# Laying 100,000 edges out on 128 partitions instead of 125 in the setup of a four-layer graph network

## The diff under test

The edges stand on 128 partitions and 784 columns: 781 whole columns, a column with the 32 edges that are left over, and two unused ones. The slot work goes in seven chunks of 112 columns, the buffers hold 14 columns, and the scatter takes a bounds check, by which the records of the empty places of the last column (slot `SKIP`) are dropped. The lines that only carry the loads of `node` and `wt` in two pieces are kept below.

```diff
-EP, EC = 125, 800
+EP, EC = 128, 784
+WHOLE = E // EP
+SPILL = E - EP * WHOLE
...
-SC = 16
-CHUNKS = 5
+SC = 14
+CHUNKS = 7
+NO_NODE = 63 * P
 CH = EC // CHUNKS
 CR = CH // (2 * SC)
...
-                attr_v = a["edge_attr_64"].rearrange("(p c) w -> p c w", c=EC)
+                attr_v = a["edge_attr_64"][0:EP * WHOLE].rearrange("(p c) w -> p c w", c=WHOLE)
+                spill_set = sem("spill_set")
...
-                        sp.dma_start(node[0][:, :], a["dst"].rearrange("(p c) -> p c", c=EC)).then_inc(nodes_in, 16)
-                        sp.dma_start(node[1][:, :], a["src"].rearrange("(p c) -> p c", c=EC)).then_inc(nodes_in, 16)
-                        sp.dma_start(wt, a["edge_weight"].rearrange("(p c) -> p c", c=EC)).then_inc(edges_in, 16)
+                        for q, v in enumerate(("dst", "src")):
+                            sp.dma_start(node[q][:, 0:WHOLE], by_edge(a[v])).then_inc(nodes_in, 16)
+                        sp.dma_start(wt[:, 0:WHOLE], by_edge(a["edge_weight"])).then_inc(edges_in, 16)
+                        sp.wait_ge(spill_set, 3)
+                        for q, v in enumerate(("dst", "src")):
+                            sp.dma_start(node[q][0:SPILL, WHOLE:WHOLE + 1], spilled(a[v])).then_inc(nodes_in, 16)
+                        sp.dma_start(wt[0:SPILL, WHOLE:WHOLE + 1], spilled(a["edge_weight"])).then_inc(edges_in, 16)
...
+                                if h and isinstance(i, int) and i:
+                                    at = WHOLE - (EC - SC)
+                                    sp.dma_start(rec[h][:, 0:at, 0:EA], attr_v[:, EC - SC:WHOLE, :]).then_inc(attr_in[h], 16)
+                                    sp.dma_start(rec[h][0:SPILL, at, 0:EA],
+                                                 a["edge_attr_64"][EP * WHOLE:E]).then_inc(attr_in[h], 16)
+                                else:
+                                    sp.dma_start(rec[h][:, :, 0:EA],
+                                                 attr_v[:, bass.ds((2 * i + h) * SC, SC), :]).then_inc(attr_in[h], 16)
...
+                        def scatter(i, h, dmas, columns):
+                            pool.wait_ge(attr_in[h], i * 16 + 16 * dmas)
+                            pool.sem_inc(tick, 1)
+                            pool.wait_ge(meta_in[h], i * 2 + 2)
+                            pool.sem_inc(tick, 1)
+                            for j in range(columns):
+                                pool.indirect_dma_start(rec_d, bass.IndirectOffsetOnAxis(ap=ixs[h][:, j:j + 1], axis=0),
+                                                        rec[h][:, j, :], None, bounds_check=SLOTS - 1, oob_is_err=False) \
+                                    .then_inc(scattered[h], 16)
+
+                        last, unused = EC // (2 * SC) - 1, EC - WHOLE - 1
+                        with pool.Fori(0, last) as i:
                             for h in range(2):
-                                ...
-                                for j in range(SC):
-                                    pool.indirect_dma_start(rec_d, bass.IndirectOffsetOnAxis(ap=ixs[h][:, j:j + 1], axis=0),
-                                                            rec[h][:, j, :], None).then_inc(scattered[h], 16)
+                                scatter(i, h, 1, SC)
+                        scatter(last, 0, 1, SC)
+                        scatter(last, 1, 2, SC - unused)
...
+                        for q in range(2):
+                            v.memset(node[q][:, WHOLE:EC], NO_NODE).then_inc(spill_set, 1)
+                        v.memset(wt[:, WHOLE:EC], 0.0).then_inc(spill_set, 1)
-                        dve.wait_ge(nodes_in, 32)
+                        dve.wait_ge(nodes_in, 64)
...
+                        st.then(v.memset(slots[:, 0, WHOLE + 1:EC], float(SKIP)))
+                        for part in (slice(SPILL, 64), slice(64, P)):
+                            st.then(v.memset(slots[part, 0, WHOLE:WHOLE + 1], float(SKIP)))
```

More of the change, by code:

```diff
@@ L277, in setup, with by_edge, spilled @@
                                      "msgs_padded"))
-                attr_v = a["edge_attr_64"].rearrange("(p c) w -> p c w", c=EC)
+                attr_v = a["edge_attr_64"][0:EP * WHOLE].rearrange("(p c) w -> p c w", c=WHOLE)
+                spill_set = sem("spill_set")
+                def by_edge(v):
+                    return v[0:EP * WHOLE].rearrange("(p c) -> p c", c=WHOLE)
+                def spilled(v):
+                    return v[EP * WHOLE:E].rearrange("(p a) -> p a", a=1)
                 nodes_in = sem("nodes_in")
@@ L340, in body @@
                                     sp.wait_ge(scattered[h], i * (16 * SC))
-                                sp.dma_start(rec[h][:, :, 0:EA],
-                                             attr_v[:, bass.ds((2 * i + h) * SC, SC), :]).then_inc(attr_in[h], 16)
-                        looped(sp, scatter_rounds, body)
+                                if h and isinstance(i, int) and i:
[6 more added lines that the diff above has]
+                                                 attr_v[:, bass.ds((2 * i + h) * SC, SC), :]).then_inc(attr_in[h], 16)
+                        body(0, True)
+                        with sp.Fori(1, scatter_rounds - 1) as i:
+                            body(i, False)
+                        body(scatter_rounds - 1, False)
                         pad_messages(0, part)
@@ L401, in _ @@
                         pool.wait_ge(filled, 16)
-                        with pool.Fori(0, EC // (2 * SC)) as i:
-                            for h in range(2):
[L404 to L407, removed]
-                                for j in range(SC):
-                                    pool.indirect_dma_start(rec_d, bass.IndirectOffsetOnAxis(ap=ixs[h][:, j:j + 1], axis=0),
-                                                            rec[h][:, j, :], None).then_inc(scattered[h], 16)
+                        def scatter(i, h, dmas, columns):
[9 more added lines that the diff above has]
+                        with pool.Fori(0, last) as i:
+                            for h in range(2):
+                                scatter(i, h, 1, SC)
+                        scatter(last, 0, 1, SC)
+                        scatter(last, 1, 2, SC - unused)
                         for h in range(2):
-                            pool.wait_ge(scattered[h], 16 * SC * (EC // (2 * SC)))
+                            pool.wait_ge(scattered[h], 16 * (SC * (last + 1) - (unused if h else 0)))
                     @block.tensor
@@ L559, in _ @@
                         st.then(v.memset(slots, 0.0))
-                        dve.wait_ge(edges_in, 16 * 5)
+                        st.then(v.memset(slots[:, 0, WHOLE + 1:EC], float(SKIP)))
+                        for part in (slice(SPILL, 64), slice(64, P)):
+                            st.then(v.memset(slots[part, 0, WHOLE:WHOLE + 1], float(SKIP)))
+                        dve.wait_ge(edges_in, 16 * 6)
                         st.then(v.tensor_scalar(fscale, wf1, 2.0 / CUTOFF, None, ALU.mult))
```

## The computation

```python
edge_index = jnp.stack([src, dst])
h = jnp.maximum(_layernorm(x, axis=-1), 0.0)
x = x + _L0_gnn_ref(h, edge_index, edge_weight, edge_weight1, ...)   # messages = x[col] * fsum(edge_weight); segment_sum
h = jnp.maximum(_layernorm(x, axis=-1), 0.0)
x = x + _L1_gnn_ref(h, edge_index, ...)                              # two rounds of attention, one head
h = jnp.maximum(_layernorm(x, axis=-1), 0.0)
x = x + _L2_gnn_ref(h, edge_index, edge_attr_64, ...)                # messages from x[src] and edge_attr_64
h = jnp.maximum(_layernorm(x, axis=-1), 0.0)
x = x + _L3_gnn_ref(h, edge_index, ...)                              # attention with eight heads
```

## Where the time went without the edit

| what | value |
| --- | --- |
| time, median of 3 runs | 7855.23 us (7854.47 to 7868.76) |
| profiled execution, its own time | 7849.15 us |
| span of the profile | 7847.1 us |
| GpSimd busy | 5484.3 us (70%) |
| VectorE busy | 3031.3 us (39%) |
| TensorE busy | 3358.7 us (43%) |
| scatters of setup (line 409) | 800, first start 267.2 us, last start 1499.5 us |
| scatters of the first layer (line 1231) | 832, first start 1522.0 us, last start 2693.4 us |
| padding of the messages | 26 transfers of 2112.0 KB |

### Profiler output for the unedited kernel

How to read it: one execution, slowest core, us unless ns; L and a number is a source line. 1 busy time by engine, 2 the same in 40 slices (tenths; PEclk the granted TensorE clock), 3 DMA queues, 4 the chain that set the end, 5 groups by cost and what they waited for, 6 DMA issues and landing times. The chain is left out here.

```text
span 7847.1 us, 86403 instructions
## 1 busy us (share of the span) xinstructions
PE 3358.7 (43%) x17325; PEld 2980.5 (38%) x17326; DVE 3031.3 (39%) x9623; ACT 1682.6 (21%) x4060; POOL 5484.3 (70%) x5252
## 2 busy tenths in 40 slices
PE   3100000144444485444442444443777775444443
PEld 1000000144444474444442444442666664444443
DVE  9888201122222365222225222225232235444444
ACT  3100000111111384222222222223222223100000
POOL 2688777777777773777774777773777771777775
PEclk9555555566666697555555655555777777556656
DMA  6132333344444462444443444443444442444444
GB/s 216 47 88 76 90 100 91 113 143 142 143 141 144 138 212 60 132 131 133 130 132 51 132 130 133 130 133 61 136 135 136 133 135 14 131 131 131 130 131 95
DMA packets 519984, 943.40 MB, mean 120 GB/s; under 512 B 221340, under 2 KB 257668, under 8 KB 519784
## 3 DMA queue, kind: packets, MB, share of 16 engines
q1 hardware_dynamic: 348392, 637.41, 24.3%
q0 software_dynamic: 171520, 305.19, 18.2%
HBM read 673.90 MB, written 270.82 MB: 120 GB/s over the span
## 5 line engine op out<-in xcount | busy, mean ns | idle before, releaser
L1323 POOL DMA_INDIRECT edge_buf<-node_table,ixr x1664 | 1610.6, 968 | 584.4 <-issue 506.5
L1323 POOL DMA_INDIRECT Y<-node_table,ixr x1664 | 1584.6, 952 | 507.1 <-issue 507.1
L409 POOL DMA_INDIRECT edge_records<-edge_buf x800 | 990.0, 1238 | 252.6 <-issue 248.1
L1231 POOL DMA_INDIRECT layer_messages<-edge_buf,ixr x832 | 908.5, 1092 | 285.2 <-issue 263.3
L1053 PE MATMUL bank<-edge_buf,Y 128*128 128x129 f32 (+2 forms) x3744 | 818.8, 405 | 215.0 <-ACT edge_buf L1467 105.9
L1481 PE MATMUL bank<-adc,turned_buf 128*128 x2496 | 341.0, 193 | 1299.9 <-DVE z L1439 855.5
L1053 PE MATMUL bank<-Y 128*128 128x129 f32 (+1 forms) x3328 | 766.8, 421 | 248.6 <-ACT Y L1467 130.5
L1053 PEld LDWEIGHTS bank<-edge_buf,Y 128*128 128x128 f32 x3744 | 757.7, 306 | 243.7 <-issue 120.1
L1433 DVE TENSOR_REDUCE pk<-bank 128x16 f32<-128x48 f32 (+1 forms) x312 | 101.3, 325 | 1882.1 <-DMA edge_buf<-node_table,ixr 952.0
L1053 PEld LDWEIGHTS bank<-Y 128*128 128x128 f32 x3328 | 712.3, 322 | 272.2 <-issue 219.8
L1481 PEld LDWEIGHTS bank<-adc,turned_buf 128*128 128x128 bf16 x2496 | 256.1, 103 | 1442.2 <-issue 1386.6
(11 more groups left out here) (276 smaller groups left out, 5175.7 us busy)
## 6 DMA issues: line engine op xcount, KB each, us to landing
Y<-onehots SPq DMA_DIRECT2D x416, 512.0 KB, 3.8
turned_buf<-onehots_turned SPq DMA_DIRECT2D x312, 256.0 KB
edge_buf<-edge_records SPq DMA_DIRECT2D x208, 288.0 KB
layer_messages<-ACC SPq DMA_DIRECT2D x26, 2112.0 KB
onehots<-Y SPq DMA_DIRECT2D x104, 512.0 KB, 2.7
XI<-layer_messages SPq DMA_DIRECT2D x78, 528.0 KB, 3.6
edge_records<-H SPq DMA_DIRECT2D x1, 29952.0 KB
onehots_turned<-turned_buf SPq DMA_DIRECT2D x104, 256.0 KB
```

The source lines that it names most:

```text
L409: pool.indirect_dma_start(rec_d, bass.IndirectOffsetOnAxis(ap=ixs[h][:, j:j + 1], axis=0), rec[h][:, j, :], None).then_inc(scattered[h], 16)
L1231: pool.indirect_dma_start(msg_d, bass.IndirectOffsetOnAxis(ap=ixr[h][:, j:j + 1], axis=0), rows[h][:, j, 0:MW], None, bounds_check=SLOTS - ...
L1323: pool.indirect_dma_start(ring[q][:, j, 0:w], None, table, bass.IndirectOffsetOnAxis(ap=ixr[q][:, j:j + 1], axis=0)).then_inc(rows_in[q], 16)
```

## Timing with the edit

The kernel now needs 2.7% less time.

The changed kernel takes 7641.62 us (median of four runs, 7636.29 to 7654.14) against 7856.05 us before (also four runs): a ratio of 0.9726, 95% interval 0.9711 to 0.9742, or 214 us less. The profiled execution took 7654.14 us at a span of 7652.4 us, the longest of the four, so stages are compared by their times from the start of the span and not by the whole span.

What follows compares the result with a forecast made beforehand. GpSimd's issue of indirect DMAs was taken as the bound: 187 us less on scatters, 205 with the earlier start, against 2 us for loads and 5 us for the tail, makes 198 us less: 7,660 us, range 7,635 to 7,705.

Steps and rivals of the forecast that it cites:

- GpSimd's issue of scatters bounds the stage: Scatter stage of setup: GpSimd's issue of indirect DMAs is the bound; a later chunk takes VectorE some 120 us against 153 us of scatters.
- The lower price belongs to the count of records: Changed scatters should run at a pitch of about 1.27 us, as the next stage's with 128 records, instead of 1.49.
- an odd count: Reason given for the 1.49 us pitch of a 125-record scatter: the odd count of records, not the record's length.
- The rival, a price by record with a dearer bounds check and 7,910 us: Scatters take 1.32 + 0.30 us, 782 some 100 us more, ending near 7,910 us; slower by over 0.2% had chance 0.05.
- 1,046 us of scatters, 187 us less: Scatter stretch of setup: 525 scatters at 1.37 us and 257 at 1.27, where 800 take 1,233 us before.
- The excess beside VectorE: While VectorE computes slots, each scatter's pitch was put 0.10 us above 1.27 us.
- An earlier start by 18 us: Start of setup's scatters: chunk 0 ends about 18 us earlier, with VectorE's rounds at 4.4 to 4.6 us instead of 5.18.
- The 2 us that I added for the second set of loads: Start of setup: a cost of 2 us for the second set of edge loads.
- A tail of 5 us from the padding that is left over: End of setup: 23 blocks of message padding remain, 36 us against 33 us for the last 26 scatters; 5 us added.
- the 36 us that I gave it: End of setup: time for the left-over padding, 12.1 MB at 335 GB/s.
- 209 for 198: The 198 is the forecast sum: 198 us less, with later stages doing the same work.

## Afterwards

### Why the prediction was right

The main cause of the 214 us is the price of one scatter on GpSimd: 0.97 us busy with 128 records, 1.19 us with 125. Sending 128 records from the old layout, three of them dropped by the bounds check, took 7696.96 us against 7854.36 us, 157 us of the gain, with layout, chunks and buffers as before. The bounds check by itself, on 125 records, was worth 14 us, so that some 143 us are the count's. The new layout ends setup another 51 us earlier (1297.18 for 1347.78 us): it has 18 scatters fewer, a slightly lower pitch and an earlier start, against a longer tail.

- *GpSimd's issue of scatters bounds the stage, before and after.* Right, up to the last scatter. After the change GpSimd waited 9.8 us for edge attributes among 782 scatters; the rest of its idle time is its own 0.30 us behind each. VectorE's slot work never held it up.
- *The lower price belongs to the count of records, read from the next stage's scatter of 128 rows at 0.97 us.* Right for the price, but the reason given, an odd count, isn't the rule: 124 records cost more than 125. The forecast came out because a count of 128 had been measured. With counts from 128 to 32 side by side, 127 records cost 2.59 us, 125 1.20, 124 1.33, 126 1.03 and 120 1.00: what counts is the number of records in a share when the count is cut by its largest divisor up to 16, at about 0.0134 us a record on 0.89 us. For 125 that divisor is 5 and a share 25 records; for 128 it is 16 and 8. The Trainium skill states this divisor as the number of DMA engines that a transfer is put on (DMA: Bandwidth & Descriptors, section Why a DMA increments its semaphore by 16 and not by 1); the times here agree with its order, but for the medians of 60 and 32 records.
- *The rival, a price by record with a dearer bounds check and 7,910 us.* It fell. The bounds check alone left a scatter of 125 records at 1.19 us and the time at 0.9983 of before, and 112 records of the old layout took 0.94 us, not 1.07.
- *1,046 us of scatters, 187 us less.* Measured 1039.2 us, 194.3 us less. In that, count and bounds check together are 156 us, by the same stretch with 128 records from the old layout (1077.4 us); the check alone shortened it by some 9 us. The 38 us from there are the 18 scatters fewer, some 24 us at 1.35 us, and a pitch that is lower by 0.018 us, 14 us in all, which no run explains. The excess beside VectorE that I put at 0.10 us on 1.27 us was 0.08 us, and behind it 0.04 us of excess was left.
- *An earlier start by 18 us.* It was 25.0 us. A round of chunk 0 took 4.28 us where I had 4.4 to 4.6: 25 x 0.90 = 22.5 us. The 2 us that I added for the second set of loads didn't come: VectorE had its edges at 6.89 us instead of 10.17, started to count at 18.63 us instead of 19.10, and began its first round at 125.56 us instead of 127.39, 1.8 us earlier.
- *A tail of 5 us from the padding that is left over.* The direction was right, the size half: from the last scatter to the next stage went from 5.7 to 15.8 us, 10.1 us more. The padding took the 36 us that I gave it, from 1250.55 to about 1287 us. (Its 23 blocks are 12.4 MB and not 12.1, since a KB of the profile is 1,024 bytes; the 380 GB/s of the windows hold the scatters' data too.) Beside it the last scatters landed 5.7 us after GpSimd's last instruction for them, and not 2.0 us, which is 3.7 us. The other 6.4 us I had left out: GpSimd's DRAIN at the end of setup took 9.05 us where it took 2.68 us. With the same padding and 125 records a scatter it took 2.19 us, so the padding alone doesn't make it long, and why it was long here stays open. GpSimd's scatters stayed at 0.97 us beside the padding.

The three misses, 7 us on the scatters, 9 on the start with the loads, 5 the other way on the tail, add up to 11 us of setup (209 for 198); they cancel in part. The measured 7641.62 us lies 18 us below the predicted 7,660 us.

### What to carry to other kernels

Look at the count of an indirect DMA before its length: give it a multiple of 16 records, or at least a count with a large divisor up to 16 (126, with its divisor 14, took 1.03 us), and let a bounds check drop the spare ones. Where the data don't divide, a padded 128 at 0.97 us beats an exact 125 at 1.19 and an exact 127 at 2.59. When a stage gets shorter, look for work that was divided by its rounds: what is left over of the padding went from two transfers of 2,112 KB to 12.4 MB behind the last round. And look at what stands between the last instruction and the barrier: here a later landing and a long DRAIN took back 10 us of the gain. Where an experiment leaves data out, compare the stage and not the whole time.

### What the runs showed of the hardware that was not expected

- One record more or less can more than double GpSimd's time for a scatter: 126, 127 and 128 records took 1.03, 2.59 and 0.99 us.
- A scatter whose bounds check drops three of its 128 records takes the 0.97 us (969 ns at least, 972 in the median) of one that drops none (969 and 974).
- The bounds check on 125 records, which drops none, made the kernel 14 us faster (0.9983); no run explains it.
- With 13 of 125 edges left out, the later gathers took 0.210 us a packet instead of 0.162 and gave a setup gain of 182 us back whole. They kept their time (22.5% of the engines for 103,359 packets from 3000 to 7550 us, 0.158 us each) when setup was shorter by 159 us with all edges in place.
- GpSimd's DRAIN at the end of setup took 9.05 us in the changed kernel and 1.37 to 2.68 us in the six others; no run explains it.
